# Slots in strips of four rows, permutations and scaling on ScalarE, in a graph network on eight cores

**Profile.** The page is one execution under the profiler, slowest core; times in us unless marked ns, Lnnn a source line. Parts: engine busy times, 40 slices in busy tenths (PEclk is TensorE's granted clock), DMA queues, the critical chain, the costliest instruction groups (busy, mean ns, idle before and its releaser), DMA issues.

```text
span 117.0 us, 4035 instructions; the slowest of 8 cores (115.4 to 117.0 us)
## 1 busy us (share of the span) xinstructions
PE 99.6 (85%) x1547; PEld 92.3 (79%) x1547; DVE 81.8 (70%) x293; ACT 47.7 (41%) x114; POOL 68.5 (59%) x90
## 2 busy tenths in 40 slices
PE   6649664999788999999999999999999999988400
PEld 6548342997667999899999989999999998988300
DVE  0141495198969998999948889799458639678750
ACT  4012123248035653564456357454624554424100
POOL 0008604854922976779077692998974558385273
PEclk9999999999999999999999999999999999999955
DMA  2799524110121021100101111112211112110011
GB/s 86 122 250 239 204 55 140 22 34 8 31 42 26 6 42 31 34 8 17 34 17 34 38 32 33 39 33 53 49 39 25 34 22 42 38 40 28 3 53 48
DMA packets 14501, 6.23 MB, mean 53 GB/s; under 512 B 11146, under 2 KB 13710, under 8 KB 14478
## 3 DMA queue, kind: packets, MB, share of 16 engines
q1 hardware_dynamic: 14222, 5.41, 20.0%
q0 software_dynamic: 256, 0.52, 1.4%
HBM read 3.16 MB, written 0.52 MB: 31 GB/s over the span
## 4 chain that ended last, share of the span: by engine, by line
PE 69%; issue 8%; DVE 8%; POOL 6%; DMA 4%; ACT 1%; POOLq 1%; SPq 1%; DVEq 0%
PE Z L568 22%; PE PS L544 8%; PE PU L512 7%; PE Z L573 7%; PE PS L530 6%; DMA CF<-in_tables_f_dram 4%; POOL out_dram L821 3%; POOL mlo L792 3%; PE Z L571 2%; PE PM L588 2%; PE Z L419 2%; PE PA L495 2%; DVE mrest L929 2%; DVE take L900 2%; DVE junk L865 2%
## 5 line engine op out<-in xcount | busy, mean ns | idle before, releaser
L568 PE MATMUL Z<-parts,take 128*128 128x128 bf16 x528 | 49.4, 221 | 2.4 <-issue 1.7
L568 PEld LDWEIGHTS Z<-parts,take 128*128 128x128 bf16 x528 | 39.4, 103 | 3.8 <-issue 3.3
L792 POOL TENSOR_TENSOR mlo<-mrest 128x512 bf16<-128x512 f32 x31 | 32.0, 1040 | 16.3 <-DVE mrest L929 16.3
L685 ACT ACTIVATE m<-Z 128x512 f32<-128x512 f32 (+1 forms) x48 | 26.9, 560 | 32.0 <-PE Z L573 27.4
L573 PE MATMUL Z<-ustack,CB 99*128 99x128 bf16 x165 | 36.5, 221 | 0.0
L929 DVE SCALAR_TENSOR_TENSOR mrest<-Z,m 128x512 f32<-128x512 f32 x32 | 21.9, 684 | 4.7 <-ACT m L685 4.6
L786 POOL TENSOR_TENSOR parts<-uvrest,parts 128x256 bf16<-128x256 f32 x16 | 10.9, 683 | 15.3 <-ACT parts L671 15.3
L900 DVE TENSOR_TENSOR take<-rank,CB 128x112 bf16<-128x112 bf16 (+9 forms) x88 | 18.3, 274 | 0.1
L530 PE MATMUL PS<-W,m 128*128 128x32 f32 (+1 forms) x96 | 16.8, 257 | 0.3 <-ACT m L685 0.3
L573 PEld LDWEIGHTS Z<-ustack,CB 99*128 99x128 bf16 x165 | 16.0, 97 | 0.0
L544 PE MATMUL PS<-Wparts,mlo 128*128 128x96 bf16 (+3 forms) x128 | 15.7, 190 | 0.0
(11 more groups left out here) (93 smaller groups left out, 159.5 us busy)
## 6 DMA issues: line engine op xcount, KB each, us to landing
ustack<-parts SPq DMA_DIRECT2D x90, 24.0 KB, 1.9
CB<-in_tables_bf_dram SPq DMA_DIRECT2D x3, 352.0 KB, 6.3
CF<-in_tables_f_dram SPq DMA_DIRECT2D x1, 289.0 KB, 6.0
adj_in<-in_adj_turned_dram SPq DMA_DIRECT2D x2, 128.0 KB, 3.5
x_in<-in_x_dram SPq DMA_DIRECT2D x2, 128.0 KB, 5.1
w1T<-in_w_turned_dram SPq DMA_DIRECT2D x1, 256.0 KB, 4.1
adj_in<-in_adj_turned_dram SPq DMA_DIRECT2D x1, 256.0 KB, 3.4
x_in<-in_x_dram SPq DMA_DIRECT2D x1, 256.0 KB, 3.8
```

Source lines behind the costliest of these rows:

```text
L568: mm(o, take[:, g, 128 * t:128 * t + 128], parts[:, s, p, D:2 * D], start=(p == 0), stop=False)
L685: nc.scalar.activation(m[:, k % 2, tiles, :], Z[q][:, 0:tiles.stop - tiles.start, :], ACT.Relu).then_inc(m_ok[q], 1)
L792: P.tensor_tensor(mlo[:, k % 2, tiles, :], rest, top(rest), ALU.subtract).then_inc(mlo_ok[q], 1)
```

**Old kernel.**

- time, median of 3 runs: 119.67 us (119.61 to 120.36)
- the profiled execution: 118.8 us, span of its slowest core 117.0 us (cores 115.4 to 117.0)
- TensorE matmul busy: 99.6 us (85%), 1547 matmuls
- VectorE busy: 81.8 us (70%)
- GpSimd busy: 68.5 us (59%)
- ScalarE busy: 47.7 us (41%)
- chain that ended last: TensorE 69%, issue 8%, VectorE 8%, GpSimd 6%, DMA 4%
- `take` (L900), 88 instructions: 18.3 us, mean 274 ns
- `perm` (L870), 8 instructions: 3.5 us, mean 482 ns
- `outs` (L985) of 7 graphs: 3.3 us, mean 499 ns
- `Wparts` (L912), 8 instructions of 498 columns: 5.4 us, mean 669 ns

**Computes.**

```python
h = x
for l in range(2):
    ai = h @ w1[l][:, :d].T
    aj = h @ w1[l][:, d:].T
    m = relu(ai[:, :, None, :] + aj[:, None, :, :] + b1[l])
    m = (m @ w2[l].T + b2[l]) * adj[..., None]
    h = h + m.sum(axis=2)
y = x + h
out = (y - mean(y)) / sqrt(var(y) + 1e-5)   # over the features
```

**Patch.**

- The slots of a region are laid out in strips of four rows: all ranks of four rows, then all ranks of the next four. Where the number of rows can't be divided by four, the strip is the region. The number of slots, the caps and the order of the rows stay.
- VectorE's `take` instructions get one more dimension for it: the same elements, in runs of 4 in place of 8 or 16.
- `perm` of the pairs 1, 2 and 3 is made by ScalarE as relu(1 - |iota - place|), with one Abs for each graph and one Relu for each pair. That of pair 0 stays on VectorE.
- The final scaling of the graphs 0 to 6 is made by ScalarE, with a shift that VectorE computes; that of graph 7 stays on VectorE.
- Steps of the second pair's preparation are put later, others are moved by a unit or two, and the warm-up matmuls are put elsewhere.

```diff
--- before.py
+++ after.py
@@ -46,14 +46,24 @@
     return l * HOLD + g % HOLD
 
 
+
+STRIP = 4
+
+
+def strip_of(n):
+
+    return STRIP if n % STRIP == 0 else n
+
+
 def slot_rows():
 
     rows, ranks, r0 = [], [], 0
     for n, cap in REGIONS:
-        for k in range(cap):
-            for i in range(n):
-                rows.append(r0 + i)
-                ranks.append(k)
+        for s in range(0, n, strip_of(n)):
+            for k in range(cap):
+                for i in range(strip_of(n)):
+                    rows.append(r0 + s + i)
+                    ranks.append(k)
         r0 += n
     return np.array(rows), np.array(ranks)
 
@@ -83,17 +93,19 @@
 BEFORE = -8
 
 
-UV_AT = [-6, -4, 1, 2, 6, 8, 12, 15, 16, 20, 23, 26, 29, 31, 34, 39]
-REST_AT = [-6, -4, 1, 2, 6, 8, 12, 15, 17, 20, 24, 25, 29, 31, 36, 39]
-MID_AT = [-3, -1, 1, 3, 6, 8, 14, 17, 19, 22, 25, 26, 30, 32, 36, 39]
-LO_AT = [-7, -3, 2, 2, 6, 8, 14, 15, 16, 22, 23, 25, 30, 30, 38, 38]
-
-
-MSG_AT = [5, 9, 12, 15, 18, 20, 23, 26, 29, 33, 35, 38, 42, 44, 47]
-DONE_AT = [5, 9, 13, 14, 19, 20, 23, 25, 31, 31, 35, 38, 43, 44, 47]
-HSUM_AT = [6, 9, 15, 15, 18, 22, 24, 26, 30, 35, 38, 38, 41, 41]
+UV_AT = [-6, -4, 1, 2, 6, 9, 12, 15, 16, 20, 23, 27, 29, 31, 34, 39]
+REST_AT = [-6, -4, 1, 2, 6, 9, 12, 15, 17, 20, 24, 26, 29, 31, 36, 39]
+MID_AT = [-4, -1, 1, 3, 6, 9, 14, 17, 19, 22, 25, 27, 29, 32, 36, 39]
+LO_AT = [-7, -3, 1, 2, 6, 9, 14, 15, 16, 22, 23, 26, 29, 30, 38, 38]
+
+
+MSG_AT = [5, 9, 11, 15, 18, 20, 23, 26, 29, 33, 35, 38, 41, 44, 47]
+DONE_AT = [5, 9, 11, 14, 19, 21, 23, 25, 31, 31, 35, 38, 43, 44, 47]
+HSUM_AT = [9, 9, 14, 15, 18, 22, 24, 26, 31, 35, 38, 38, 41, 41]
 
 GROUPS = [(0, 1), (2, 3), (4, 5), (6, 7)]
+
+PERM_DVE = (0,)
 GROUP_OF = [c for c, graphs in enumerate(GROUPS) for g in graphs]
 
 TAKES = [(0, 3), (3, 6), (6, 11)]
@@ -101,41 +113,42 @@
 QUAD_TAKES = [[i for i, (a, b) in enumerate(TAKES) if ENDS[a] < 512 * q + 512 and ENDS[b] > 512 * q] for q in range(QUADS)]
 
 PLACE = dict(
-    dve_nzT=[-14, -13, 2, 24],
-    pe_key=[-16, -9, 7, 28],
-    dve_place=[-14, -12, 7, 27],
-    pe_xT=[-16, -6, 11, 38],
-    act_xT=[-13, 1, 9, 35],
+    dve_nzT=[-15, -13, -3, 24],
+    pe_key=[-16, -9, 7, 29],
+    dve_place=[-15, -12, 6, 27],
+    act_perm=[-11, -10, 7, 30],
+    pe_xT=[-15, -6, 11, 38],
+    act_xT=[-13, 0, 11, 37],
     pe_adj1=[-16, -2, 9, 31],
-    act_adj1=[-14, -7, 8, 32],
-    pe_adj2=[-15, -2, 10, 37],
-    act_adj2=[-13, -6, 11, 37],
-    pool_adj=[-3, 0, 14, 42],
-    dve_nz=[-13, -5, 12, 38],
-    pe_rank=[-9, 1, 14, 42],
-    dve_rank=[-11, -3, 13, 40],
-    pe_rowsum=[5, 14, 26, 48],
+    act_adj1=[-15, -6, 8, 32],
+    pe_adj2=[-15, -1, 12, 37],
+    act_adj2=[-13, -1, 11, 37],
+    pool_adj=[-3, -1, 14, 42],
+    dve_nz=[-13, -4, 12, 38],
+    pe_rank=[-9, 1, 13, 42],
+    dve_rank=[-11, -4, 13, 40],
+    pe_rowsum=[5, 14, 26, 49],
     act_rowsum=[5, 13, 26, 49],
-    pool_base=[8, 22, 29, 49],
-    pe_index=[33, 42, 51, 64],
-    dve_index=[31, 41, 52, 67],
-    dve_take0=[-10, -4, -3, 13, 17, 18, 46, 61],
-    dve_take1=[-9, -9, 4, 5, 18, 32, 42, 60],
-    dve_take2=[-8, -10, 11, 11, 22, 31, 49, 60],
-    pe_value=[4, 7, 16, 19, 34, 43, 56, 70],
-    dve_W=[3, 7, 16, 21, 31, 41, 58, 70],
+    pool_base=[8, 19, 24, 50],
+    pe_index=[39, 42, 51, 65],
+    dve_index=[37, 40, 53, 66],
+    dve_take0=[-11, 1, -3, 13, 17, 18, 46, 61],
+    dve_take1=[-8, -9, 5, 13, 15, 32, 42, 61],
+    dve_take2=[-6, -5, 7, 11, 20, 31, 49, 61],
+    pe_value=[4, 7, 16, 24, 34, 43, 56, 70],
+    dve_W=[4, 7, 16, 21, 31, 41, 58, 70],
 )
 
-WARM_FIRST = 30
-WARM_AT = {-16: 12, -14: 4, -13: 4}
+WARM_FIRST = 12
+WARM_AT = {-16: 4, -9: 4, -2: 14, -1: 6}
 
 NORMS = [(0, 1), (2, 3), (4, 5), (6,), (7,)]
 NORM_AT = dict(
-    dve_stats=[45, 71, 89, 94, 101],
-    act_root=[52, 78, 92, 99, 104],
-    dve_rstd=[53, 83, 89, 102, 106],
-    dve_out=[55, 84, 98, 102, 107],
-    pool_store=[60, 90, 96, 99, 100],
+    dve_stats=[45, 71, 89, 95, 101],
+    act_root=[52, 73, 92, 99, 104],
+    dve_rstd=[52, 81, 90, 100, 107],
+    out=[55, 84, 98, 102, 107],
+    pool_store=[60, 89, 96, 96, 100],
 )
 
 LAST_SUMS_AT = 98
...
@@ -704,6 +718,16 @@
                 all_of, columns = span(c)
                 taken(bank, (step, c), o[:, all_of, :], columns)
 
+            def perm_step(c):
+
+                all_of, _ = span(c)
+                act.wait_ge(read["PA"], number("PA", ("key", c)))
+                for g in GROUPS[c]:
+                    nc.scalar.activation(far[:, g, :], iota, ACT.Abs, scale=-1.0, bias=place[:, g:g + 1]).then_inc(far_ok, 1)
+                act.wait_ge(far_ok, sum(len(GROUPS[a]) for a in range(c + 1) if a not in PERM_DVE))
+                nc.scalar.activation(perm[:, all_of, :], far[:, all_of, :], ACT.Relu, scale=-1.0, bias=1.0)\
+                    .then_inc(perm_ok, len(GROUPS[c]))
+
             def rowsum_copy(c):
 
                 all_of, columns = span(c)
@@ -713,6 +737,12 @@
                     last = nc.scalar.activation(rowb2[:, l, all_of, :], PA[:, 0:columns], ACT.Identity, scale=b2col[:, l:l + 1])
                 last.then_inc(read["PA"], 1)
 
+            def out_step(c):
+                act.wait_ge(shift_ok, c + 1)
+                for g in NORMS[c]:
+                    nc.scalar.activation(outs[:, g, :], y[:, g, :], ACT.Identity, scale=rstd[:, g:g + 1], bias=shift[:, g:g + 1])\
+                        .then_inc(outs_ok, 1)
+
             def root_step(c):
                 act.wait_ge(quarter_ok, c + 1)
                 a, b = NORMS[c][0], NORMS[c][-1] + 1
@@ -722,8 +752,14 @@
                 for c in due("act_xT", n): prepared("PA", "xT", c, xT)
                 for c in due("act_adj1", n): prepared("PB", "adj1", c, adj1)
                 for c in due("act_adj2", n): prepared("PB", "adj2", c, adjw[:, :, 0, :])
+                for c in due("act_perm", n):
+                    if c not in PERM_DVE:
+                        perm_step(c)
                 for c in due("act_rowsum", n): rowsum_copy(c)
                 for c in norms_due("act_root", n): root_step(c)
+                for c in norms_due("out", n):
+                    if c < len(NORMS) - 1:
+                        out_step(c)
 
             def unit(n):
                 k, q = divmod(n, QUADS)
...
@@ -865,6 +904,8 @@
                     last = V.tensor_scalar(junk[:, 1, g, :], PA[:, 128 * i:128 * i + 128], PA[:, columns + i:columns + i + 1],
                                            None, ALU.is_gt, ALU.add, accum_out=place[:, g:g + 1])
                 last.then_inc(read["PA"], 1)
+                if c not in PERM_DVE:
+                    return
                 dve.wait_ge(read["PA"], number("PA", ("key", c)))
                 for g in GROUPS[c]:
                     V.tensor_scalar(perm[:, g, :], iota, place[:, g:g + 1], None, ALU.is_equal).then_inc(perm_ok, 1)
@@ -894,9 +935,11 @@
                 for n in range(*TAKES[i]):
                     rows, cap = REGIONS[n]
                     r0, off = sum(r for r, _ in REGIONS[:n]), sum(r * c for r, c in REGIONS[:n])
-                    o = take[:, g, off:off + rows * cap].rearrange("p (k i) -> p k i", i=rows)
-                    c = rankc[:, off:off + rows * cap].rearrange("p (k i) -> p k i", i=rows)
-                    r = rank[:, g, r0:r0 + rows].rearrange("p (k i) -> p k i", k=1).broadcast_to((128, cap, rows))
+                    strip = strip_of(rows)
+                    o = take[:, g, off:off + rows * cap].rearrange("p (s k i) -> p s k i", k=cap, i=strip)
+                    c = rankc[:, off:off + rows * cap].rearrange("p (s k i) -> p s k i", k=cap, i=strip)
+                    r = rank[:, g, r0:r0 + rows].rearrange("p (s k i) -> p s k i", k=1, i=strip)\
+                        .broadcast_to((128, rows // strip, cap, strip))
                     last = V.tensor_tensor(o, r, c, ALU.is_equal)
                 last.then_inc(take_ok, 1)
 
@@ -980,6 +1023,9 @@
                     last = V.tensor_scalar(refined[:, one], quarter[:, one], inv[:, one], root[:, one], ALU.mult, ALU.add)
                 norm_then(last)
                 norm_then(V.reciprocal(rstd[:, a:b], refined[:, a:b]))
+                if c < len(NORMS) - 1:
+                    V.scalar_tensor_tensor(out=shift[:, a:b], in0=meanvar[:, a:b, 0], scalar=-1.0, in1=rstd[:, a:b],
+                                           op0=ALU.mult, op1=ALU.mult).then_inc(shift_ok, 1)
 
             def norm_out(g, done):
                 V.tensor_scalar(outs[:, g, :], rows(g), meanvar[:, g, 0:1], rstd[:, g:g + 1], ALU.subtract, ALU.mult)\
...
@@ -1006,8 +1051,10 @@
                     for g in due(f"dve_take{i}", n): take_step(g, i)
                 for c in due("dve_index", n): index_copy(c)
                 for g in due("dve_W", n): W_step(g)
-                for step in ("dve_stats", "dve_rstd", "dve_out"):
-                    for c in norms_due(step, n): norm_step(step, c)
+                for step in ("dve_stats", "dve_rstd", "out"):
```

(15 more changed lines are left out.)

**Outcome.** Run time went up by 3.1%.

The changed kernel takes 123.9 us (median of 4 runs, 123.03 to 125.47); the kernel before took 119.64 us in the same comparison (119.47 to 120.36). It is slower: the ratio is 1.0307, with a 95% interval of 1.0238 to 1.0376.

What follows compares the result with a forecast made beforehand. Latency bounds the kernel up to the first Z matmul at 19.97 us, TensorE from 40 us. Gains 2.2 + 0.5 + 1.0 + 0.3 = 4.0 us, less 0.5 for new waits: 116.2 us, range 113.6 to 119.0.

Steps and rivals of the forecast that it cites:

- the term for new waits: New waits where pair 1 comes late: 0.5 us lost, taken off the 4.0 us of gains.
- VectorE's relief: VectorE loses about 7 us (six permutations, seven scalings, narrower Wparts), worth little while TensorE is full.
- The strongest other side: Runs of four make the 88 takes half as long again, TensorE waits: 121.5 us; slower by over 1%: 0.08.
- Narrower sums: Body: sums at most 48 columns wide give 2.2 us; value step and last three tiles' fp32 sums some 0.5.
- The head: Before Z: twelve warm-up matmuls go, twenty come right before Z, pair 1's permutation leaves VectorE: 1 us net gained.
- The half-rate Z matmuls: First Z tiles' matmuls took 0.107 us each, later ones 0.06; new warm-up matmuls may end that sooner.
- The last scalings: Final scalings taken off VectorE: 0.3 us gained.

**Why the prediction was wrong.**

**The outcome.** The prediction was 116.2 us, 3.5 us faster; the kernel took 123.9, 4.3 us slower. The main cause is the new placement of the steps that build `take` on VectorE. With those three rows of the table put back and all else of the change kept, the kernel took 119.99 us, so they account for 3.9 of the 4.3 us. The one move that mattered most put the last five take instructions of graph 4 one unit earlier, ahead of the step in which VectorE adds up the sums that TensorE needs for its next messages. There they ran under nearly 4 us of unbroken GpSimd work and lasted 2.9 us in place of the 0.76 that such a block takes while GpSimd is idle, and TensorE waited for the sums behind them. Moving this block alone back behind the sums, where it lasted 2.7 us, took the kernel to 121.85 us. The new code is not the main cause: with it, and with every table of steps as before, the kernel took 120.93 us.

**The step that failed** is the term for new waits: 0.5 us, "where pair 1 comes late". It was a lump for the second pair, and the moves of the later pairs' steps were put at nothing without a reason. The measured loss is at graph 4, in the third pair: from the start of ScalarE's relu of unit 9 to that of unit 12 (there are 48 units, three for each turn) a core took 9.2 us in place of 4.3. The kernel before already had the price of such a block in its timeline, under GpSimd's work and behind the sums:

```profile
45.27 0.41 DVE L941 TENSOR_REDUCE sT<-PS 128x80 f32<-128x240 f32 x1 [0.57 <-PE PS L544]
...
47.04 2.20 DVE L900 TENSOR_TENSOR take<-rank,CB 128x176 bf16<-128x176 bf16 x5
```

VectorE was 89% busy there (17.83 of the 20 us from 40 to 60), so a move by one unit across a step that TensorE waits for was worth microseconds and not tenths.

**VectorE's relief was the second error.** The prediction took 7 us off VectorE. Its busy time fell by 0.8 us (81.8 to 81.0), mainly because the takes grew by 5.4 us (18.3 to 23.7): 40 of 88 overlapped GpSimd's work, not 20. The work that left VectorE was real, but the new order put what remained under the other engine.

**The strongest other side** was named with a wrong mechanism. It said that runs of four elements would make takes half as long again and that TensorE would wait for them, 121.5 us. Runs of four cost nothing: the takes that overlap no GpSimd work took 213 ns, and 219 before. With the slots in the order of before and all else of the change kept, the time was 124.33 us and not less. That TensorE would wait for takes was right.

**Narrower sums, 2.2 us and 0.5:** the mechanism holds and the size was too high. The twelve sum matmuls of a turn's second unit, half of which were 96 columns wide, now take 0.31 us in the chain where they took 0.41. With the strips alone on the kernel before, the seven cores whose clock did not fall between 30 and 38 us had spans of 112.2 to 115.5 us where the cores of the kernel before had 115.4 to 117.0, about 2 us less. From unit 12 to 45, which is 11 turns, the strips were worth 1.1 us in both comparisons (56.6 to 55.5 alone, 57.3 to 56.2 within the changed kernel); 2.7 us for all 16 turns would be 1.9 for these. The Trainium skill, page TensorE: Matmul & The Clock Gate, section "Wait — 56ns, not 53.3ns?", says that matmuls do not start closer than about 25 ns apart however narrow they are. The trace agrees: these twelve, now 36 and 48 columns wide, take 0.31 us, 0.026 us each. But the kernel with the strips alone took 119.37 us against 119.67: in one core the granted clock fell to 0.50 for most of 30 to 38 us, and the slowest core is what counts.

**The head, 1 us net, and the waits of the second pair, 0.5:** together 0.5 us gained, and 0.7 us was left at unit 9, but by luck. The first relu came 2.7 us earlier, and the first four units then took 2.0 us more. The half-rate Z matmuls did go, as forecast: in the slowest core before, the first Z matmuls started 0.107 us apart until 22.7 us, and in the changed kernel, behind the new warm-up matmuls, 0.057 us apart from the first one on.

**The last scalings, 0.3 us:** nothing. From unit 45 to the end the kernels took 13.91 and 13.97 us. ScalarE's scaling takes 484 ns and needs a shift from VectorE first, 488 ns for a pair, where VectorE's own scaling took 499.

**What stays open:** of the 3.9 us of the take rows, 1.9 is not assigned to one move: with graph 4's other moved block alone put back the kernel took 123.06 us, which is not clear of the changed kernel's spread. The 2.0 us that the first four units lost were not taken apart; with the take rows put back these units took 14.4 us by the median (13.2 in the changed kernel, 11.2 before), 12.2 to 12.6 in the three cores whose clock did not fall and 14.3 to 15.0 in the five where it did; with all tables put back the loss is gone (10.3). With the take rows put back the kernel is no faster than before either (119.99 and 119.67). Its two fastest runs took 117.55 and 118.72 us, with a mean clock of 0.96 in the slowest core; in the other eight that was 0.92 to 0.93. In the profiled run the clock fell between 25 and 33 us in five cores. No run here took that fall away, so it is not shown that it is the whole difference.

**What to carry to other kernels.**

Before a step is moved in a static schedule, ask of each queue what now stands behind it and which engine waits for that; price the step at its longest appearance in the trace and not at its shortest. VectorE instructions that read twice from SBUF belong in GpSimd's gaps: count how many overlap it before and after a change, since busy time alone hides a doubling. Look at all the cores before a saving on TensorE is judged: with the narrower sums alone seven cores were about 2 us faster, and the kernel was not, because in the eighth the granted clock fell in a stretch where TensorE also sat idle at times.

**What the runs showed of the hardware.**

- A block of five bf16 takes of 112 to 176 elements took 0.76 us with GpSimd idle and up to 2.89 us under GpSimd's work. Single ones went from 240 ns to over 1 us.
- Reading and writing in runs of 4 elements in place of 16 cost VectorE nothing: 176 elements took 231 to 243 ns where no GpSimd work overlapped (three instructions), 238 to 250 before (five).
- With the narrower sums alone the granted clock fell to 0.50 in one core and stayed at 1.00 in the seven others between 30 and 38 us, though all ran the same program. These 8 us held 70 matmuls in the one and 108 in core 1. In the 4 us ahead of the fall (26.9 to 30.9) TensorE was busy 3.05 us in both of these cores. Why the clock fell in one and not in the other was not found.
